# A graph layer with a feed-forward block: the first stage in another order, and pieces of the backward sort in quarters

### What does this kernel compute?

```python
def typed_pass(feat, W, bias, src_idx, dst_idx, etypes, norm_per_edge, n):
    proj = jnp.einsum('ni,rio->rno', feat, W)
    m = proj[etypes, src_idx] + bias
    m = m * norm_per_edge[:, None]
    return segment_sum(m, dst_idx, num_segments=n)

f = layernorm(x)
m_forward = typed_pass(f, Wf, fwd_bias, src, dst, etypes, inv_degree(dst)[dst], n)
m_backward = typed_pass(f, Wb, bwd_bias, dst, src, etypes, inv_degree(src)[src], n)
s = f @ loop_weight
x = x + (s + s + self_bias + m_forward + m_backward)

z = layernorm(x)
weights = z @ wr + br                       # router: the 3124 highest of 6250 are kept
y = gelu(z[sel] @ w1 + b1) @ w2 + b2
x = x + (z with y * weights put at sel)     # on the normed rows, added to x
```

### What was edited?

The first load of x covers four blocks in place of fourteen. The forward weights come in two halves by relation, with a semaphore of their own for the second, for which TensorE waits after the fourth bank of block 0. The other loads (x in further parts, the edges' sources and types, the small tensors) are issued between the stores of blocks 0 to 2. Statistics are taken for blocks 0 to 3, then for 4 to 13 behind the third count chunk, and for the rest in four parts between the steps that turn counts into keys. The fill of the key array moves there as well. TensorE's ten count chunks and four picks move to listed bank numbers, over eight written-out blocks in place of six. The forward key transposes stand ahead of the last projected block. In the sorts, a transpose, a copy and a quadrant exchange are cut into `pieces` parts, which is 1 in the forward sort and 4 in the backward one.

```diff
+    FIRST = 4
+    SECOND_AFTER = 2
+    X_LOAD = 12
+    COUNT_AT = (4, 6, 9, 16, 19, 22, 25, 28, 30, 33)
+    PICK_AT = (34, 38, 44, 46)
+    UNROLLED = 8
...
-            sp.dma_start(h[:, 0:AHEAD, :], x[0:AHEAD * P, :].rearrange("(b p) d -> p b d", p=P)).then_inc(S["x_first"], 16)
-            sp.dma_start(ends_i[0][0:EP, :], dst.rearrange("(p c) -> p c", c=EC)).then_inc(S["dst_in"], 16)
-            for c in range(KC):
-                sp.dma_start(wrel[:, c], wf[:, c * P:(c + 1) * P, :].rearrange("r p o -> p r o")).then_inc(S["wf_in"], 16)
-            sp.dma_start(ends_i[1][0:EP, :], src.rearrange("(p c) -> p c", c=EC)).then_inc(S["edges_in"], 16)
-            sp.dma_start(typ_i[0:EP, :], etype.rearrange("(p c) -> p c", c=EC)).then_inc(S["edges_in"], 16)
-            sp.dma_start(h[:, AHEAD:NB - 1, :], x[AHEAD * P:(NB - 1) * P, :].rearrange("(b p) d -> p b d", p=P)).then_inc(S["x_in"], 16)
...
+            sp.dma_start(h[:, 0:FIRST, :], x[0:FIRST * P, :].rearrange("(b p) d -> p b d", p=P)).then_inc(S["x_first"], 16)
+            for r in (0, R // 2):
+                for c in range(KC):
+                    sp.dma_start(wrel[:, c, r:r + R // 2],
+                                 wf[r:r + R // 2, c * P:(c + 1) * P, :].rearrange("r p o -> p r o")).then_inc(S["wf_late" if r else "wf_in"], 16)
+                if r == 0:
+                    sp.dma_start(ends_i[0][0:EP, :], dst.rearrange("(p c) -> p c", c=EC)).then_inc(S["dst_in"], 16)
+
+            def load_more(a):
+
+                if a == 0:
+                    sp.dma_start(h[:, FIRST:AHEAD, :], x[FIRST * P:AHEAD * P, :].rearrange("(b p) d -> p b d", p=P)).then_inc(S["x_second"], 16)
+                    sp.dma_start(ends_i[1][0:EP, :], src.rearrange("(p c) -> p c", c=EC)).then_inc(S["src_in"], 16)
+                else:
+                    load_x(0)
+                    sp.dma_start(typ_i[0:EP, :], etype.rearrange("(p c) -> p c", c=EC)).then_inc(S["type_in"], 16)
...
                     sp.dma_start(t[bass.ds(i, 1), :, a * (R * D // 2):(a + 1) * (R * D // 2)].rearrange("a p f -> (a p) f"),
                                  stage[:, a, :]).then_inc(stored[a], 16)
+                    if load is not None:
+                        load(a)
...
-            with sp.Fori(0, NB) as i:
+            store_block(table_f, 0, 0, load=load_more)
+            store_block(table_f, 1, 1, load=last_of_x)
+            store_block(table_f, 2, 2, load_small)
+            with sp.Fori(3, NB) as i:
                 store_block(table_f, i, i)
...
             dve.wait_ge(S["x_first"], 16)
-            first_statistics(0, AHEAD)
+            first_statistics(0, FIRST)
...
+                    if n == SECOND_AFTER:
+                        dve.wait_ge(S["x_second"], 16)
+                        first_statistics(FIRST, AHEAD)
                 dve.wait_ge(S["hot_ready"], 2 * (d + 1) * (EC // W))
-                if d == 0:
-
-                    dve.wait_ge(S["x_in"], 32)
-                    first_statistics(AHEAD, NB)
+            dve.wait_ge(S["type_in"], 16)
+            dve.wait_ge(S["x_in"], 64)
+            late_stats = [AHEAD + (NB - AHEAD) * n // 4 for n in range(5)]
             for d in range(2):
...
+                if d == 0:
+                    link(v.memset(skeys[:, :, :], bits_as_float(SENTINEL)))
+                count_statistics(*late_stats[2 * d:2 * d + 2])
                 dve.wait_ge(S["hist_sum"], d + 1)
                 v.tensor_tensor(hist_c[:, :], bank[2][:, 0:64], sel_lo, ALU.mult).then_inc(S["hist_picked"], 1)
+                count_statistics(*late_stats[2 * d + 1:2 * d + 3])
                 dve.wait_ge(S["hist_total"], d + 1)
...
+            aggregate_statistics(AHEAD, NB)
...
-                put(v.transpose(to, cur))
+                for n in range(pieces):
+                    at = slice(n * LANE // pieces, (n + 1) * LANE // pieces)
+                    put(v.transpose(to[:, at], cur[:, at]))
...
-                    put(v.tensor_scalar(to[32 * q:32 * q + 32], cur[32 * w:32 * w + 32], -1.0, None, ALU.mult))
+                    for n in range(pieces):
+                        at = slice(n * LANE // pieces, (n + 1) * LANE // pieces)
+                        put(v.tensor_scalar(to[32 * q:32 * q + 32, at], cur[32 * w:32 * w + 32, at], -1.0, None, ALU.mult))
...
-                        v.tensor_copy(now[0], was[0]).then_inc(done, now[1] - was[1])
+                        for n in range(pieces):
+                            at = slice(n * LANE // pieces, (n + 1) * LANE // pieces)
+                            v.tensor_copy(now[0][:, at], was[0][:, at]).then_inc(done, 1)
+                        if now[1] - was[1] > pieces:
+                            dve.sem_inc(done, now[1] - was[1] - pieces)
...
-            for i in range(6):
+            for i in range(UNROLLED):
                 def count_between(k):
-                    if i < 5 and k % 4 == 3:
-                        count_chunk(2 * i + k // 4)
-                    if i == 5 and k % 2 == 1:
-                        pick_counts(k // 2)
+                    at = i * PB + k
+                    if at == PB // 2 - 1:
+                        pe.wait_ge(S["wf_late"], KC * 16)
+                    if at in COUNT_AT:
+                        count_chunk(COUNT_AT.index(at))
+                    if at in PICK_AT:
+                        pick_counts(PICK_AT.index(at))
...
-            project(NB - 1, (NB - 1) % 2)
...
             for q in range(4):
                 turn_keys(0, skeys[:, 0, :], q, bank[q])
+            project(NB - 1, (NB - 1) % 2)
```

More of the change, by code:

```diff
@@ L70, in gnn_ffn_kernel @@
     assert (EARLY - 1) * NORMS + CHUNK == NB
+    assert PICK_AT[-1] < UNROLLED * PB and UNROLLED % 2 == 0
     WAYS = 15
@@ L198, in gnn_ffn_kernel @@
         ps_s = bank[7]
-        names = ("x_first dst_in x_in edges_in bias_in wf_in wb_in loop_in ffn_in const_ready dve_chain stats_ready "
+        names = ("x_first x_second dst_in x_in src_in type_in bias_in wf_in wf_late wb_in loop_in ffn_in const_ready dve_chain stats_ready "
                  "hot_ready hist_chunk hist_masked hist_sum hist_picked hist_total "
@@ new lines, in load_x, with load_small @@
+            def load_x(n):
+                start, stop = AHEAD + n * X_LOAD, min(AHEAD + (n + 1) * X_LOAD, NB - 1)
+                sp.dma_start(h[:, start:stop, :], x[start * P:stop * P, :].rearrange("(b p) d -> p b d", p=P)).then_inc(S["x_in"], 16)
+            def load_small():
+                for c in range(KC):
+                    sp.dma_start(loop_sb[:, c], loop_w[c * P:(c + 1) * P, :]).then_inc(S["loop_in"], 16)
+                    sp.dma_start(wr_sb[:, c:c + 1], wr[c * P:(c + 1) * P, :]).then_inc(S["bias_in"], 16)
+                for n, b in enumerate((fwd_bias, bwd_bias, self_bias, b2)):
+                    sp.dma_start(bias_bc[:, n, :], b.rearrange("(a d) -> a d", a=1).broadcast_to([P, D])).then_inc(S["bias_in"], 16)
+                sp.dma_start(b1_sb[:, :], b1.rearrange("(c p) -> p c", p=P), allow_slow_non_contiguous=True).then_inc(S["bias_in"], 16)
+                sp.dma_start(br_sb[:, :], br.rearrange("(a d) -> a d", a=1).broadcast_to([P, 1])).then_inc(S["bias_in"], 16)
@@ L251, in restore, with store_block @@
                 sp.dma_start(h[:, start:stop, :], x_self[start * P:stop * P, :].rearrange("(b p) d -> p b d", p=P)).then_inc(S["restored"], 16)
-            def store_block(table, i, n, between=None):
+            def store_block(table, i, n, between=None, load=None):
                 t = table.rearrange("(b p r) d -> b p (r d)", p=P, r=R)
@@ L264, in store_block, with last_of_x @@
                         between()
-            with sp.Fori(0, NB) as i:
+            def last_of_x(a):
+                load_x(1 + a)
+                if a == 1:
+                    sp.wait_ge(S["const_ready"], 1)
+                    sp.dma_start(h[0:LAST, NB - 1, :], x[(NB - 1) * P:N, :]).then_inc(S["x_in"], 16)
+            store_block(table_f, 0, 0, load=load_more)
+            store_block(table_f, 1, 1, load=last_of_x)
+            store_block(table_f, 2, 2, load_small)
+            with sp.Fori(3, NB) as i:
                 store_block(table_f, i, i)
@@ L416, in _ @@
             copy_turned(0, 0)
-            project_pairs(0, AHEAD - 2, 0)
+            project_pairs(0, FIRST - 2, 0)
+            project_out(FIRST - 2, FIRST - 1, 0)
             act.wait_ge(S["stats_ready"], 2)
+            project_out(FIRST - 1, FIRST, 1)
+            project_pairs(FIRST, AHEAD - 2, 0)
+            act.wait_ge(S["stats_ready"], 3)
             project_pairs(AHEAD - 2, NB - 1, 0)
@@ L434, in _ @@
             project_ring(SPLIT, 0)
-            act.wait_ge(S["x_in"], 64)
+            act.wait_ge(S["x_in"], 6 * 16)
             project_out(SPLIT + 1 + NB, SPLIT + 2, (1 + NB) % 2, SPLIT + 1)
@@ L473, in keep @@
                         between(2 * q + 1)
-            act.wait_ge(S["stats_ready"], 3)
+            act.wait_ge(S["stats_ready"], 4)
             norm_block(0, 2 * NB)
```

(24 more changed lines are left out.)

### Where does the old version spend its time?

One profiled execution on the slowest core, in us unless ns is written; L12 is line 12 of the kernel. 1 busy time (PEld: TensorE's weight loads), 2 busy tenths in 40 slices (PEclk: granted clock), 3 DMA queues, 4 the chain that ended last, 5 costly groups with the idle time before them and its releaser, 6 DMA issues.

```text
span 5450.7 us, 70148 instructions
## 1 busy us (share of the span) xinstructions
PE 4635.9 (85%) x11956; PEld 2310.0 (42%) x11956; DVE 2947.4 (54%) x7502; ACT 2124.7 (39%) x4933; POOL 3213.5 (59%) x3350
## 2 busy tenths in 40 slices
PE   5999988787777777777875898999999988998899
PEld 2444434444444444444443333333333333333666
DVE  6899927666566666667434333333333333333552
ACT  2344444444444444444444333333333333332721
POOL 0000027777777777777776777777777777776000
PEclk8999999999999999999998555555555555555899
DMA  5333344444444445444545333333333333335000
GB/s 164 139 151 149 153 170 152 153 148 148 148 155 153 153 155 164 153 155 150 181 159 124 105 105 105 105 105 105 105 105 105 105 105 105 105 105 92 0 27 20
DMA packets 223413, 679.06 MB, mean 125 GB/s; under 512 B 59669, under 2 KB 90963, under 8 KB 198218
## 3 DMA queue, kind: packets, MB, share of 16 engines
q0 software_dynamic: 159936, 436.95, 28.7%
q1 hardware_dynamic: 63370, 241.11, 11.4%
HBM read 463.02 MB, written 214.80 MB: 124 GB/s over the span
## 4 chain that ended last, share of the span: by engine, by line
PE 37%; POOL 26%; DMA 18%; issue 11%; DVE 4%; POOLq 1%; SPq 1%; DVEq 1%; ACT 0%; ACTq 0%
POOL g_mem L335 26%; PE bank L1096 16%; PE bank L1146 14%; DMA g_mem<-table_f,rows_i 13%; DMA g_mem<-table_b,rows_i 4%; PE bank L1231 3%; PE bank L1218 3%; DVE acc_mem L861 1%; POOLq L329 1%; DVEq L851 1%; PE bank L1088 1%; SPq L231 1%; POOLq L334 0%; DVE h_mem L676 0%; DVE h_mem L682 0%
## 5 line engine op out<-in xcount | busy, mean ns | idle before, releaser
L1146 PE MATMUL bank<-g_mem,oh_mem 128*128 128x257 f32 x6664 | 2835.3, 534 | 691.5 <-DMA g_mem<-table_f,rows_i 351.7
L861 DVE TENSOR_TENSOR acc_mem<-bank,acc_mem 128x257 f32 x3332 | 1416.4, 425 | 2073.3 <-PE bank L1146 1800.4
L1146 PEld LDWEIGHTS bank<-g_mem,oh_mem 128*128 128x128 f32 x6664 | 1365.4, 243 | 2274.8 <-DVE acc_mem L861 1457.9
L335 POOL DMA_INDIRECT g_mem<-table_f,rows_i x1666 | 1632.7, 980 | 1135.6 <-DVE loc_f L835 627.7
L335 POOL DMA_INDIRECT g_mem<-table_b,rows_i x1666 | 1578.4, 947 | 529.8 <-issue 464.8
L386 ACT ACTIVATE oh_mem<-iota_f,loc_f 128x128 f32<-128x128 f32 x3332 | 993.8, 387 | 1586.6 <-DVE loc_f L835 1586.6
L1096 PE MATMUL bank<-w_mem,xts 128*128 128x512 f32 x3136 | 1461.9, 606 | 30.9 <-ACT stage L403 19.4
L403 ACT ACTIVATE stage<-bank 128x512 f32<-128x512 f32 x784 | 461.8, 594 | 1367.2 <-PE bank L1096 1343.9
L1096 PEld LDWEIGHTS bank<-w_mem,xts 128*128 128x128 f32 x3136 | 601.7, 195 | 603.6 <-issue 549.5
L389 ACT ACTIVATE oh_mem<-oh_mem 128x2176 f32<-128x2176 f32 x196 | 395.4, 2017 | 6.2
L682 DVE TENSOR_TENSOR h_mem<-h_mem 128x256 f32<-128x256 f32 x904 | 320.9, 419 | 0.0
(11 more groups left out here) (175 smaller groups left out, 1194.8 us busy)
## 6 DMA issues: line engine op xcount, KB each, us to landing
table_f<-stage SPq DMA_DIRECT2D x98, 1024.0 KB, 3.8
table_b<-stage SPq DMA_DIRECT2D x98, 1024.0 KB, 4.5
g_mem<-table_f,rows_i POOLq DMA_INDIRECT x1666, 2.8
g_mem<-table_b,rows_i POOLq DMA_INDIRECT x1666, 2.7
out<-h_mem SPq DMA_DIRECT2D x48, 128.0 KB, 1.7
h_mem<-in_x SPq DMA_DIRECT2D x1, 4352.0 KB
w_mem<-in_wf SPq DMA_DIRECT2D x2, 2048.0 KB, 25.3
w_mem<-in_wb SPq DMA_DIRECT2D x2, 2048.0 KB, 13.6
```

The source lines that it names most:

```text
L335: g.indirect_dma_start(grow[:, s, 0:D], None, table, bass.IndirectOffsetOnAxis(rows_i[:, half, s:s + 1], 0)).then_inc(gathered[s], 16)
L861: v.tensor_tensor(to, ring[t % 4][:, 0:D + 1], to, ALU.add).then_inc(S["added"], 1)
L1146: te.matmul(ring[t % 4][:, 0:D + 1], onehot[:, half, s, :], grow[:, s, :], start=True, stop=True).then_inc(S["mm_done"], 1)
```

### How fast was the old version?

| what | value |
|---|---|
| median of three runs | 5453.54 us (5452.42 to 5454.58) |
| the profiled execution: time, span | 5452.47 us, 5450.7 us |
| busy share of TensorE, VectorE, ScalarE, GpSimd | 85%, 54%, 39%, 59% |
| mean granted TensorE clock over the run | 0.811 |
| chain that ended last | PE 37%, POOL 26%, DMA 18%, issue 11% |
| DMA in the first 60 us | 12.66 MB, mean 211 GB/s |
| store of a half block (1024 KB) | 3.8 us to landing |

### What did the forecast say?

TensorE bounds the first stage at 13.95 us a block, about 85 us of its head lost. From 5453.5 us, minus 41 gained there, plus 4 given back: 5416.5, predicted as 5416 us, 5398 to 5434.

### Faster or slower?

Run time went down by 0.96%.

The changed kernel takes 5401.3 us (median of four, 5396.05 to 5402.6) against 5452.98 us before (four runs on the same chip): ratio 0.9904, 95% interval 0.9892 to 0.9916. That is 51.7 us less. The profiled execution took 5400.1 us, with a span of 5398.4 us at a mean granted TensorE clock of 0.812.

What follows compares the result with a forecast made beforehand.

Steps and rivals of the forecast that it cites:

- TensorE's idle time in the head of the first stage: First stage, up to 179 us: about 85 us of TensorE's time lost, 44 to remain, a gain of 41 us.
- The three losses that the forecast named: Head of first stage: wait for all weights, stores behind SyncE's loads until 57.5 us, 11.5 us of statistics between count chunks.
- The head's remaining loss: Head of first stage: 44 us stay lost, from loads beside four blocks' stores (20 to 44) and late counts and picks.
- The step that allowed 10 us for late counts and picks: Head of first stage: late counts and picks add some 10 us to the loss that stays.
- The bound that the head is held by its loads: Head of first stage: 21 MB of loads and stores take 76 to 100 us, so 20 to 44 us stay lost.
- The key transposes ahead of the last block: End of first stage: forward key transposes, hidden before under the 18.21 us weight reload, give back about 3.7 us.
- quartering a 2.30 us transpose: Backward sort on VectorE: cut into quarters, it lets nothing in between in program order; counted 0 ± 4 us.
- The forecast's strongest way to a slower time: Finer loads delay stores and early half-blocks; smaller backward pieces cost VectorE 0.3 us each: 5460 us; slower given 0.02.

### Why was the prediction right, and which terms it sized wrong?

The forecast was 5416 us, between 5398 and 5434, and faster; 5401.3 us is faster and near the lower end. It had 37 us of gain and 51.7 were measured, so three terms of its sum were off.

**The main cause, as forecast: TensorE's idle time in the head of the first stage.** The stage is TensorE's at 13.95 us a block before and after, and its lost time moves the end one for one: the reload of the backward weights, which follows the stage's last store, starts at 730.98 us in place of 773.85, 42.9 us sooner. That is 82% of the 52.3 us by which the profiled executions differ. With only the sort of the keys put back as it was, the ratio to before was 0.9920, so 44 us of the gain stay.

**The three losses that the forecast named are the right ones**: the wait for all of the weights, stores behind SyncE's loads, and statistics between the counts. Read from the two traces: the first matmul of the stage starts at 12.5 us in place of 31.8, for a new wait of 6.0 us for the second half of the weights. The wait for stage buffers, which are free again only when SyncE has stored them, is 2.4 us in place of 17.2. The wait for VectorE's input to a count chunk (a piece of the histograms that TensorE counts between its blocks) is 0 in place of 7.9, and the one for a pick (a small matmul out of these counts) 0 in place of 4.1. These are 40.1 us (31.8 + 17.2 + 7.9 + 4.1 - 12.5 - 6.0 - 2.4). Each was undone alone in the changed kernel: with all loads ahead of the stores the reload started 21.6 us later, with the statistics between the counts 28.0, with both halves of the weights awaited 12.0. Those add up to 61.6, more than the 44.6 us of lost time that the change removes (84.6 before, 40.0 after, counted below), so they aren't shares of it: a part undone alone brings a wait of its own, as the 13.5 us that the statistics then wait for x.

**The head's remaining loss, taken as 44 us, measured 40.0.** At the even pace the stage's 392 banks (49 blocks of eight, four matmuls each) at 1.717 us and 49 pairs of transposes at 0.22 need 683.9 us. They ended at 768.52 us before (84.6 lost) and end at 725.64 after, of which 1.75 are key transposes (40.0 lost). Of the 40.0, TensorE stands for 20.2, ten count chunks take 12.8 (12 were reckoned), and the banks take 5.6 more than at the even pace. The step that allowed 10 us for late counts and picks failed: TensorE waits for no chunk and no pick any more. The bound that the head is held by its loads held only in part: TensorE felt 6.0 us of wait for the second half of the weights, and 2.4 us for one store behind loads.

**The key transposes ahead of the last block cost 1.75 us, not 3.7.** The 3.7 us were read from the transposes of the backward sort, which took 231 ns apiece there (3.7 over 16); here it is 109 (1.75 over 16) on the chain. These two steps give 6 us of what the forecast missed (14.7 by the medians, 15.3 by the two profiled executions); the passes, 9.4 us shorter, give the rest.

**The step that failed: that quartering a 2.30 us transpose lets nothing in between, since VectorE works in program order, and so counts 0 ± 4 us.** It looked at VectorE's own order and at the transpose alone. There it was right: in the 30 forward passes in which most of the backward sort is merged (13 to 42), the pieces of each cut operation ran on VectorE with nothing between them. What the quarters let in is another engine. In the kernel before, 17 gather issues of GpSimd in these passes took more than 1.5 us, up to 2.2, where one takes 0.95, all beside a whole copy (1.2 us) or quadrant exchange (1.2 us) of VectorE; after the change none does. The 39 gathers beside whole transposes averaged 0.946 us: the transpose, the longest piece, never stretched them. With the copies and the exchanges alone quartered, in the kernel before, the time fell from 5459.41 to 5448.65 us in the same rounds, the passes from 1314.06 to 1306.60, and the longest gather from 2201 to 1266 ns; with the sort whole again in the changed kernel the passes took 11 us longer, 1315.70 us in place of 1304.65, and 16 gathers above 1.5 us came back. TensorE's wait for gathered rows in these passes goes with it: 212.4 us before and 213.7 with the sort whole again, against 198.3 in the changed kernel and 201.3 with copies and exchanges alone quartered. So this is a second cause, worth some 9 to 10 us, and the strongest rival, that the shifted first stage had shortened the passes, falls. Whether the quartered transposes add some 2 us of their own stays open.

The Trainium skill has the mechanism under "SBUF — State Buffer", section "Who interferes with whom": a copy or a scalar operation of VectorE between SBUF operands can run in a mode that holds the ports it shares with GpSimd for the whole instruction, and the other engine waits. The trace agrees: gathers took up to 2.2 us beside such operations. The ports themselves no trace shows.

The forecast's strongest way to a slower time, loads that hold up every early store and smaller pieces that burden VectorE, did occur in kind: a store took 12.7 us to land behind loads, and VectorE worked 9.4 us longer in the passes. Neither made the kernel slower: TensorE felt 2.4 us of the first, and in the passes it waited for VectorE's sums 66.8 us in place of 63.2. With the sort whole again in the changed kernel that was 67.3, so even these few us can't be put down to the pieces.

### What carries over to other kernels?

Before a stage that one engine bounds, count what that engine needs at the even pace and subtract: the rest is the loss, and its waits in the trace say which load, store or neighbour to move. Bring in first only what the first tiles need, put the remaining loads between the first stores where both share one issuing queue, and put work that nobody waits for soon (here the later statistics) behind the work that another engine awaits. Where VectorE and GpSimd run together and another engine waits for what GpSimd gathers, look at the longest GpSimd instructions and what VectorE ran beside them: cutting long copies and scalar operations can pay even though it makes VectorE's work longer, here by 9.4 us in the passes.

### What was not expected of the hardware?

- A gather issue stretches with the VectorE operation beside it, not with VectorE's load: 0.946 us beside whole transposes of 2.30 us, 2.17 and 2.20 beside exchanges of 1.2 us, at most 1.18 beside quarters of 0.4.
- A wait of TensorE costs more than its length. In the kernel before it stood idle from 54 to 71.5 us; the granted clock of 60 to 70 us was 0.50 of full, the lower of its two levels (1.2 of 2.4 GHz), and the two banks after the wait took 6.77 us where two take 3.44 at the even pace. After the 22.25 us wait with the loads ahead of the stores, four banks took 8.98 us for 6.9. Most of the first stage's gain that the waits don't explain (44.6 - 40.1 = 4.5 us) is this: its banks took 682.8 us of TensorE's time before and 678.7 after.
- An early start was worth more than the work done in it. The four banks on the first half of the weights took 9.0 us; taken away, they cost 12.0 us, with 3.3 of them as a longer wait for stage buffers (5.67 us in place of 2.38); the two banks behind that wait took 6.05 us in place of 3.70.
